# Attention with background projection on one core: the background piece moved from behind the next score pair to directly behind the value products

**Profile.** One profiled execution on the slowest core, in us unless ns is written; L12 is line 12 of the kernel. 1 busy time (PEld: TensorE's weight loads), 2 busy tenths in 40 slices (PEclk: granted clock), 3 DMA queues, 4 the chain that ended last, 5 costly groups with the idle time before them and its releaser, 6 DMA issues.

```text
span 1323.7 us, 20416 instructions
## 1 busy us (share of the span) xinstructions
PE 1189.8 (90%) x7888; PEld 374.6 (28%) x7888; DVE 673.2 (51%) x1209; ACT 1124.7 (85%) x1346; POOL 133.7 (10%) x152
## 2 busy tenths in 40 slices
PE   0885999999999999999999999999999999868894
PEld 0442222222222222222222222222222223346563
DVE  5675444564446444534444443333334443698987
ACT  2473999999999999999999999999999998647572
POOL 3232010001000100000000000000000011130113
PEclk9997999999999999999999999999999999989998
DMA  5132011111111111110000000000110000000003
GB/s 184 41 82 85 25 33 32 33 32 34 32 32 32 34 32 32 35 34 28 30 29 26 25 25 24 25 25 25 28 32 30 29 5 1 1 0 1 1 20 108
DMA packets 32668, 45.03 MB, mean 34 GB/s; under 512 B 5121, under 2 KB 24697, under 8 KB 32571
## 3 DMA queue, kind: packets, MB, share of 16 engines
q1 hardware_dynamic: 32275, 43.46, 11.0%
q10 hardware_dynamic: 296, 0.27, 0.1%
HBM read 31.00 MB, written 12.58 MB: 33 GB/s over the span
## 4 chain that ended last, share of the span: by engine, by line
PE 40%; ACT 25%; issue 20%; DVE 13%; POOL 1%; DMA 1%; ACTq 0%; SPq 0%; DVEq 0%; POOLq 0%
ACT work L604 22%; PE ps L1409 17%; PE ps L1396 11%; PE ps L1237 3%; DVE stats L724 3%; PE ps L1312 2%; PE ps L1244 2%; PE ps L1290 2%; DVE work L1130 1%; PE ps L1417 1%; DVE v_sb L1091 1%; DVE y_sb L1091 1%; DVE y_sb L768 1%; DVE v_sb L978 1%; POOL k_three L346 1%
## 5 line engine op out<-in xcount | busy, mean ns | idle before, releaser
L604 ACT ACTIVATE work<-ps 128x1024 f32<-128x1024 f32 x1024 | 971.9, 1023 | 68.1 <-PE ps L1396 64.3
L1409 PE MATMUL ps<-work,v_head 128*32 128x512 f32 x4096 | 547.2, 606 | 0.4 <-ACT work L604 0.4
L1396 PE MATMUL ps<-q_three,k_three 64*128 64x512 f16 x2048 | 397.1, 387 | 36.8 <-ACT work L604 22.8
L901 DVE TENSOR_REDUCE group_max<-ps 128x2 f32<-128x1024 f32 x256 | 312.9, 1225 | 198.9 <-PE ps L1290 198.9
L1396 PEld LDWEIGHTS ps<-q_three,k_three 64*128 64x128 f16 x2048 | 98.1, 93 | 609.2 <-ACT work L604 504.9
L1409 PEld LDWEIGHTS ps<-work,v_head 128*32 128x32 f32 x4096 | 80.6, 108 | 130.4 <-issue 118.9
L987 DVE COPY oT<-ps 128x512 f32<-128x512 f32 x32 | 22.1, 691 | 184.1 <-PE ps L1409 184.1
L1290 PE MATMUL ps<-group_sums,q_three 48*128 48x512 f16 x512 | 99.7, 387 | 9.1 <-DVE group_sums L896 5.5
L374 POOL TENSOR_TENSOR v_head<-v_sb,one_col 128x256 f32<-128x256 f32 x32 | 19.6, 614 | 554.4 <-PE ps L1409 554.4
L1230 PE MATMUL ps<-ident_sb,token 128*128 128x128 f32 x168 | 25.0, 297 | 53.4 <-DVE token L822 38.6
L908 DVE TENSOR_SCALAR shift_row<-ps 16x128 f16<-16x128 f32 x32 | 8.9, 279 | 81.2 <-PE ps L1297 81.2
(11 more groups left out here) (168 smaller groups left out, 859.3 us busy)
## 6 DMA issues: line engine op xcount, KB each, us to landing
k_three<-k_parts SPq DMA_DIRECT2D x62, 128.0 KB
q_three<-q_parts SPq DMA_DIRECT2D x62, 128.0 KB
x_sb<-in_x SPq DMA_DIRECT2D x8, 512.0 KB, 7.9
out<-y_sb SPq DMA_DIRECT2D x8, 512.0 KB, 2.9
k_three<-k_parts SPq DMA_DIRECT2D x62, 64.0 KB
q_parts<-parts SPq DMA_DIRECT2D x16, 240.0 KB, 5.0
k_parts<-parts SPq DMA_DIRECT2D x16, 240.0 KB, 5.9
k_three<-k_parts SPq DMA_DIRECT2D x62, 60.0 KB
```

Of the source, the lines that this page charges most:

```text
L604: nc.scalar.activation(probs[:, (g * KB + kb) % PROBS, :].rearrange("p (f a q) -> p f a q", f=2, a=2)[:, :, half, :], ps[:, half * 2:half ...
L901: nc.vector.tensor_reduce(group_max[:, g % 2, :, pair], ps[:, bank:bank + 2, :], AX_X, ALU.max).then_inc(s_gmax, 1)
L1396: last = nc.tensor.matmul(ps[:, half * 2 + n, :], kT[g % 3][rows, kb * P:(kb + 1) * P], qT[g % 3][rows, half * CT:(half + 1) * CT], start= ...
L1409: last = nc.tensor.matmul(ps[c * VW:(c + 1) * VW, 6 + g % 2, :], v_head[:, g % 2, kb, :], probs[:, (g * KB + kb) % PROBS, c * CT:(c + 1) * ...
```

**Old kernel.**

| What | Value |
|---|---|
| profiled execution, time / span | 1325.49 us / 1323.7 us |
| TensorE matmul busy | 1189.8 us (90%) |
| ScalarE busy | 1124.7 us (85%) |
| VectorE busy | 673.2 us (51%) |
| exponentials (line 604): busy / idle before | 971.9 us / 68.1 us |
| of that idle time, put down to the score matmuls (line 1396) | 64.3 us |
| the same idle time in 130 to 540 us / 540 to 1200 us | 43.8 us / 24.3 us |
| mean weight load of the value products (line 1409) | 108 ns |

**Task.**

```python
x = x + layernorm(attn(layernorm(x)))
x = x + layernorm(ffn(layernorm(x)))
# attn: v = log_map(mu, x)
q, k = proj_h(v @ Wq.T), proj_h(v @ Wk.T)        # clip, x0 = sqrt(1 + sum(sp**2) + eps)
vv = (v @ Wv.T) by heads
sc = (-q[0] * k[0] + q[1:] . k[1:]) / dh ** 0.5  # 2048 x 2048 for each of 32 heads
out = softmax(sc) @ vv
```

**Change tried.** In each step of a head the call of the background piece moves from behind the next step's first score pair (and the pair scores or transposes that follow it) to directly behind the value products. The next step's first score pair then comes behind the piece, and in steps without pair scores it stands directly before the second pair. Nothing that is computed changes.

```diff
                     if kb > 0:
                         weigh(g, kb - 1)
                     elif g > 0:
                         weigh(g - 1, KB - 1)
+                    late_piece(g, kb)
                     if kb + 1 < KB:
                         scores(g, kb + 1, 0)
                     elif not last:
                         scores(g + 1, 0, 0)
...
                     if kb == G_TURN and not last:
                         turn_max(g + 1, 5)
-                    late_piece(g, kb)
                     if last and kb < 2 * BC:
```

**Outcome.** The edit hardly moved the run time (+0.5%).

The changed kernel took 1334.19 us (median of 17 runs, 1331.35 to 1336.85), the kernel before 1327.57 us (17 runs, 1324.40 to 1330.01): 6.6 us slower, a ratio of 1.005 with a 95% interval of 1.004 to 1.006. The profiled execution has a span of 1329.8 us beside 1323.7 us.

What follows compares the result with a forecast made beforehand. TensorE was taken to set the pace in 75 steps with a piece; a step of 2.27 us would take 2.17 to 2.21, so 75 times 0.08, or 6 us, all on the path, giving 1323 us, range 1315 to 1331.

Steps and rivals of the forecast that it cites:

- TensorE sets the pace in the steps with a piece: 75 steps of heads 0 to 11: TensorE runs 2.27 us without a gap; ScalarE needs 1.98 and waits 0.29 us.
- Two adjacent pairs save 0.11 us: Score pairs of a piece step, standing together, hold TensorE 0.53 us, not twice 0.32, through one fewer 64/128-row change.
- A return from 128 rows may save something more behind the value products: Behind the value products, a return from 128 rows may save something like the 0.11 us; no row isolated it.
- The dependence on the exponentials: Second pair can't start before about 2.41 us behind its step's first pair, TensorE needing 2.37; takes back part of saving.
- 75 times 0.08, or 6 us, all on the path: Total gain over the 75 steps with a piece in heads 0 to 11, each gaining 0.06 to 0.10 us.
- Step 9 gains nothing because its piece waits for the last maximum: Step 9 most likely gains nothing, its piece coming sooner behind the last maximum that it waits for.
- The named way to a slower end: Weight loads show before each piece, the wait eats the saving: 75 times 0.1 us more, about 1337 us; slower 0.09.

**Why the prediction was wrong.**

The change made the kernel 6.6 us slower where 6 us faster was forecast. The main cause is the late refill of ScalarE: with the piece ahead of the next step's first score pair, the exponentials of that pair start behind the piece, and in the first step without a piece TensorE stands until they are done. Two runs show it. With the last piece of each run of consecutive steps with pieces put back (27 of 75), the kernel took 1325.28 us, 2.3 us under the kernel before, and in head 1 the steps behind a run were 1.85 and 1.53 us long, as before the change. With only those 27 moved it took 1335.12 us, 7.5 us over the kernel before, and these steps were 2.21 us long, as in the changed kernel.

- **TensorE sets the pace in the steps with a piece: right.** Shortening such a step from 2.26 or 2.27 us to 2.16 to 2.21 us shortened the head where ScalarE was not starved behind it: in head 1 by 0.40 us, from 33.56 to 33.16, with the last piece of each run put back.
- **Two adjacent pairs save 0.11 us: right.** They hold TensorE 0.53 us in place of twice 0.32.
- **A return from 128 rows may save something more behind the value products: wrong.** They hold TensorE 1.00 us whether a pair or a piece follows.
- **The dependence on the exponentials: the mechanism was seen, but only in the steps with a piece.** The prediction worked out that a second pair can't start before about 2.41 us behind the first pair of its step, and set that against a step with a piece, where TensorE has 2.37 us of work: an estimate of 2.17 to 2.21 us for the step; steps 11 to 14 of head 1 measured 2.16 to 2.21. The step that failed is the next one, "75 times 0.08, or 6 us, all on the path": it took the gain of the piece steps for the gain of the head and put the steps without a piece at nothing. The same 2.41 us hold in the first step behind a run, where there is no piece to fill them; at a head's end that step holds value products of 1.00 us and two pairs of 0.53, two figures that the prediction had. Measured in head 1 of the changed kernel: first pair at 185.56 us, second pair of the following step at 187.98, which is 2.42 us, where TensorE could have made it at 187.61 (0.20 us behind the transpose's start); at the head's end first pair at 199.10, second at 201.53, which is 2.43 us, where TensorE could have made it at 200.86 (0.22 us behind the pair at 200.64). So 0.36 us are lost in step 10 and 0.68 us in the next head's step 0, against 0.51 us gained in six steps with a piece.
- **Step 9 gains nothing because its piece waits for the last maximum: right, and it cost more than that.** The piece of step 8 now stands ahead of the pair scores whose maximum is awaited, and the piece of step 9 comes one pair earlier: a gap of 0.17 us, where the saved 0.11 us would have been. Without that wait in nine heads the changed kernel took 1332.63 us, and its heads 1 to 13 took 1.60 us less; the wait is a part of the loss and not its main cause.
- **The named way to a slower end, weight loads that show in front of each piece and a wait that eats the saving, 0.1 us in each of 75 steps: wrong as to the loads and the place.** Value products and piece hold 1.00 and 0.63 us in either order, the piece's weight load is shown as starting together with the piece in both kernels (189.46 us before, 189.30 after), and 48 moved pieces made the kernel faster. A wait did eat the saving, but behind the runs and not in each step. That its 1337 us came near the measured time was luck.

Why the piece's old place was a good one at the end of a run can be read from ScalarE: there the first pair is made ahead of the piece, so an exponential runs while the piece does. ScalarE idled 0.29 to 0.36 us at each piece of head 1 before the change. In the moved order it idles 0.59 us at the first piece of a run, 0.62 us at the piece of step 9, 0.70 us at that of step 15 and 0.22 to 0.28 us at the others, and the exponentials run on later into a step that TensorE could have done in 1.53 or 1.85 us.

**What to carry to other kernels.**

When two engines feed each other through two buffers, a step's gain on the engine that sets the pace is not the gain of the loop: ask what the other engine has in hand at the moment when the filler work ends, and time the first step without filler by the chain (here pair start to exponential 0.43 us, two exponentials 1.94 us, next pair 0.05 us behind them). Here filler (the pieces) ahead of the producer's work (the score pair) drained the consumer, ScalarE; filler behind that work was covered by the consumer's. An order that is better inside a run of filler can be kept there and left at the last filler of the run: that mix took 1325.28 us, where all moved took 1334.19 us and none moved 1327.60 us.

**What the runs showed of the hardware.**

A score pair holds TensorE 0.10 us longer if the matmuls behind it divide the array otherwise: 0.22 to 0.23 us if pair scores or another pair follow (183.00 to 183.23 in the changed kernel), 0.32 us if the value products or a transpose follow (187.98 to 188.30, 187.09 to 187.41). A piece of two matmuls pays more: it holds 0.63 us ahead of a pair, while in the kernel before eight matmuls of the same form with others on 128 rows behind them hold 1.73 us (62.78 to 64.51), or 0.43 us for two, 0.20 less. The value products, on 32 columns each, hold 1.00 us whether a pair on 64 rows or an undivided piece follows. Counted as changes of division, the new order has three in a step where the old one had four, and the saved 0.11 us fits the one that is gone. The page "TensorEngine Tiling (Array Packing)" of the Trainium skill, section Tiling Modes, says that a change of tiling mode, and not of the tile alone, drains the engine; these rows agree with it and put a size on the delay. They do not prove the reason: what follows at the higher price is also f32 where pairs and pair scores are f16, and no run separates the two.

The heads are exact to a hundredth: within one profile each of the four head lengths comes back in every group of four within 0.01 us, so that an effect of 0.17 us in a head can be read from one profile while whole runs of one kernel spread over 5 us.
